# The x loads behind the first ones move to Pool's DMA queue, the stores of the results to SP's

### Which function is being tuned?

```python
def _gn(v, G=32, eps=1e-5):
    g = v.reshape(B_, H_, W_, G, C_ // G)
    m = jnp.mean(g, axis=(1, 2, 4), keepdims=True)
    s = jnp.var(g, axis=(1, 2, 4), keepdims=True)
    return ((g - m) / jnp.sqrt(s + eps)).reshape(v.shape)

out = _gn(x)
for axis in range(1, x.ndim):
    s, w = jnp.split(out, 2, axis=axis)
    out = _recon_axis(s, w, h0, h1, axis)   # upsample by 2, filter s with h0 and w with h1, add
return x + out
```

### Which lines change?

The x tiles from the 11th on, their front parts and the extra statistics data of the third and fourth image are issued from Pool's queue, in the order they had. SP's queue keeps the first loads and then stores each unit's result; behind the store of unit v it issues the residual load of unit v + 3, which waits for the store of unit v - 1. A semaphore is incremented from one queue only, so the first round of x loads has semaphores of its own (`x_first`, `extra_first`).

```diff
+        def x_landed(v):
+            return (x_first[v], 16) if v < RING else (x_loaded[v % RING], 16 * (v // RING))
...
@@ SP's queue
             for v in range(RS):
-                load_resid(v)
+                load_resid(sp, v)
             for v in range(UNITS, RING):
-                load_x(v)
-            for v in range(ALL):
-                b, u = divmod(v, UNITS)
-                if u == 0 and b + 1 < B:
-                    load_extra(b + 1)
-                if v + RING < ALL:
-                    if u == 0:
-                        for w in range(2):
-                            load_front(v + RING + w)
-                    load_x(v + RING)
-                if v >= 3 and v - 3 + RS < ALL:
-                    load_resid(v - 3 + RS)
+                load_x(sp, v)
+            load_extra(sp, 1)
+            for v in range(ALL - 1):
+                sp.wait_ge(added, RANGES * (v + 1))
+                sp.dma_start(out[v // UNITS, v % UNITS], resid[v % RS][:, :]).then_inc(stored[v % RS], 16)
+                if v >= 1 and v + 3 < ALL:
+                    load_resid(sp, v + 3)
...
             sp.wait_ge(last_stored, 4 * 16)
+            for s in range(RS):
+                sp.wait_ge(stored[s], 16 * ((ALL - 1 - s + RS - 1) // RS))
@@ Pool's queue
-            for v in range(ALL - 1):
-                pool.wait_ge(added, RANGES * (v + 1))
-                pool.dma_start(out[v // UNITS, v % UNITS], resid[v % RS][:, :]).then_inc(stored[v % RS], 16)
-            for s in range(RS):
-                pool.wait_ge(stored[s], 16 * ((ALL - 1 - s + RS - 1) // RS))
+            for v in range(ALL):
+                b, u = divmod(v, UNITS)
+                if u == 0 and b and b + 1 < B:
+                    load_extra(pool, b + 1)
+                if v + RING < ALL:
+                    if u == 0:
+                        for w in range(2):
+                            load_front(pool, v + RING + w)
+                    load_x(pool, v + RING)
```

More of the change, by code:

```diff
@@ L208, in wavelet_preact_kernel @@
         ones_ready = sem("ones_ready")
+        x_first = [sem(f"x_first{s}") for s in range(RING)]
         x_loaded = [sem(f"x_loaded{s}") for s in range(RING)]
@@ L211, in wavelet_preact_kernel @@
         front_loaded = {u: sem(f"front_loaded{u}") for u in FRONT}
+        extra_first = sem("extra_first")
         extra_loaded = sem("extra_loaded")
@@ L241, in z_count, with extra_landed @@
             return c_count(b, k, j) + (b - 1) * RANGES
+        def x_landed(v):
+            return (x_first[v], 16) if v < RING else (x_loaded[v % RING], 16 * (v // RING))
+        def extra_landed(b):
+            return (extra_first, 16 * (b + 1)) if b < 2 else (extra_loaded, 16 * (b - 1))
         def unit_of(g):
@@ L248, in hw_count, with load_x, load_front, load_extra @@
             return (b * STRIPS + n) * RANGES + j + 1
+        def load_x(queue, v):
+            if v >= RING:
+                queue.wait_ge(c_done, c_count(*divmod(v - RING, UNITS), RANGES - 1))
+            at = PRODUCT0[FRONT_RANGES] * P if v >= RING and v % UNITS in FRONT else 0
+            queue.dma_start(x_ring[v % RING][:, at:], x[v // UNITS, v % UNITS, :, at:]).then_inc(x_landed(v)[0], 16)
+        def load_front(queue, v):
+            queue.wait_ge(c_done, c_count(*divmod(v - RING, UNITS), FRONT_RANGES - 1))
+            at = PRODUCT0[FRONT_RANGES] * P
+            queue.dma_start(x_ring[v % RING][:, 0:at], x[v // UNITS, v % UNITS, :, 0:at]
+                         ).then_inc(front_loaded[v % UNITS], 16)
+        def load_extra(queue, b):
+            if b >= 1:
+                queue.wait_ge(extra_used, b)
+            queue.dma_start(x_extra[:, :], extra[b]).then_inc(extra_landed(b)[0], 16)
+        def load_resid(queue, v):
+            s = v % RS
+            if v >= RS:
+                queue.wait_ge(stored[s], 16 * (v // RS))
+            queue.dma_start(resid[s][:, :], resid_in[v // UNITS, v % UNITS]).then_inc(resid_loaded[s], 16)
         block = ctx.enter_context(nc.Block())
@@ L253, in _ @@
         def _(sp):
[L254 to L279, removed]
             for v in range(UNITS):
@@ L287, in _ @@
                     at = cut
-                sp.dma_start(x_ring[v][:, at:], x[0, v, :, at:]).then_inc(x_loaded[v], 16)
+                sp.dma_start(x_ring[v][:, at:], x[0, v, :, at:]).then_inc(x_first[v], 16)
                 if v == 1:
-                    load_extra(0)
+                    load_extra(sp, 0)
                 if v == 2:
@@ L378, in channels @@
                         pe.wait_ge(front_loaded[k], 16 * b)
-                    pe.wait_ge(x_loaded[v % RING], 16 * (v // RING + 1))
+                    pe.wait_ge(*x_landed(v))
                     if k == 0:
@@ L539, in unit_stats @@
                 if piece == (FRONT_PIECES if v >= UNITS and u in FRONT else (parts or [0])[-1]):
-                    dve.wait_ge(x_loaded[v % RING], 16 * (v // RING + 1))
+                    dve.wait_ge(*x_landed(v))
                 if piece == 1:
@@ L549, in extra_stats @@
             def extra_stats(b):
-                dve.wait_ge(extra_loaded, 16 * (b + 1))
+                dve.wait_ge(*extra_landed(b))
                 for n in range(RE):
```

### What did one profiled run look like?

How to read it: one execution, slowest core, us unless ns; L and a number is a source line. 1 busy time by engine, 2 the same in 40 slices (tenths; PEclk the granted TensorE clock), 3 DMA queues, 4 the chain that set the end, 5 groups by cost and what they waited for, 6 DMA issues and landing times.

```text
span 422.1 us, 14790 instructions; the slowest of 8 cores (413.9 to 422.1 us)
## 1 busy us (share of the span) xinstructions
PE 360.7 (85%) x6116; PEld 348.7 (83%) x6116; DVE 243.2 (58%) x535; ACT 196.2 (46%) x376; POOL 20.3 (5%) x42
## 2 busy tenths in 40 slices
PE   0000999999998989989999988999988989999996
PEld 0000988999998989989889987999988889999996
DVE  2788647997563519976555429876565412333343
ACT  0010066444445595433437694244437496554561
POOL 0000300000000000000000000000000000000000
PEclk9999999999998999999999999999999999999999
DMA  7999999999999979999999999999996473666525
GB/s 203 323 333 340 314 326 332 323 321 344 279 318 317 309 261 297 339 351 300 326 296 263 331 288 304 331 326 324 333 321 223 127 269 116 236 227 235 209 104 200
DMA packets 17922, 119.47 MB, mean 283 GB/s; under 512 B 2496, under 2 KB 3008, under 8 KB 6976
## 3 DMA queue, kind: packets, MB, share of 16 engines
q1 hardware_dynamic: 13392, 86.01, 66.4%
q0 software_dynamic: 4464, 32.51, 18.9%
HBM read 84.95 MB, written 33.55 MB: 281 GB/s over the span
## 4 chain that ended last, share of the span: by engine, by line
PE 79%; SPq 7%; issue 5%; DMA 4%; DVE 3%; ACT 1%; POOL 1%; DVEq 0%; ACTq 0%; POOLq 0%
PE ps_hw L416 51%; PE ps_c L393 27%; DMA masks_sb<-masks 4%; SPq L286 3%; DVE records L526 2%; SPq L288 2%; ACT z L479 1%; SPq L293 1%; PE ps_stat L355 0%; SPq L294 0%; POOL taps_sb L329 0%; DVE resid L657 0%; DVE z L640 0%; PE ps_stat L370 0%; POOL taps_sb L326 0%
## 5 line engine op out<-in xcount | busy, mean ns | idle before, releaser
L416 PE MATMUL ps_hw<-m_hw,z 128*64 128x112 f32 (+1 forms) x3212 | 241.4, 266 | 9.2 <-issue 8.7
L416 PEld LDWEIGHTS ps_hw<-m_hw,z 128*64 128x64 f32 (+1 forms) x3212 | 224.3, 153 | 15.5 <-issue 10.8
L479 ACT ACTIVATE z<-ps_c 64x448 f32<-64x448 f32 (+1 forms) x310 | 157.1, 507 | 156.2 <-PE ps_c L393 152.3
L657 DVE TENSOR_TENSOR resid<-ps_hw,resid 128x496 f32<-128x496 f32 (+2 forms) x160 | 99.2, 620 | 147.3 <-PE ps_hw L416 145.4
L393 PE MATMUL ps_c<-mc_full,x_ring 115*64 115x96 f32 x2816 | 142.4, 247 | 6.9 <-issue 3.7
L393 PEld LDWEIGHTS ps_c<-mc_full,x_ring 115*64 115x64 f32 x2816 | 129.9, 137 | 11.7 <-issue 10.4
L526 DVE BATCH_NORM_STATS2 records<-x_ring 128x6 f32<-128x512 f32 (+1 forms) x192 | 113.8, 636 | 11.0 <-DMA x_ring<-x 10.8
L347 POOL DMA_DIRECT2D out<-resid x31 | 16.7, 537 | 346.4 <-DVE resid L661 346.4
L355 PE MATMUL ps_stat<-shares,ones 128*128 128x18 f32 (+1 forms) x16 | 3.3, 290 | 29.8 <-DVE shares L568 29.8
L355 PEld LDWEIGHTS ps_stat<-shares,ones 128*128 128x128 f32 x16 | 2.8, 222 | 30.3 <-issue 29.8
L424 PE MATMUL ps_hw<-ones 128*128 128x128 f32 x64 | 10.5, 341 | 10.8 <-DVE records L526 10.8
(11 more groups left out here) (27 smaller groups left out, 23.9 us busy)
## 6 DMA issues: line engine op xcount, KB each, us to landing
resid<-resid_in SPq DMA_DIRECT2D x32, 1024.0 KB, 15.6
out<-resid POOLq DMA_DIRECT2D x31, 1024.0 KB, 11.6
x_ring<-x SPq DMA_DIRECT2D x18, 1408.0 KB, 12.9
x_ring<-x SPq DMA_DIRECT2D x6, 896.0 KB, 11.0
x_ring<-x SPq DMA_DIRECT2D x8, 640.0 KB, 20.0
x_extra<-extra SPq DMA_DIRECT2D x4, 1200.0 KB, 19.1
x_ring<-x SPq DMA_DIRECT2D x6, 768.0 KB, 18.6
x_ring<-x SPq DMA_DIRECT2D x8, 512.0 KB, 17.4
```

The lines of the kernel that those rows point to most:

```text
L416: mm = nc.tensor.matmul(ps_hw[g % BANKS_HW][at:at + step, i * OWN:i * OWN + N1], z[:, FIRST[j] + i, at:at + step], m_hw[:, (n + 1) % 2, :] ...
L479: ins = nc.scalar.activation(to[:, :, q, :], src[q * 64:q * 64 + 64, 0:n * CO].rearrange("p (n c) -> p n c", c=CO), ACT.Copy)
L657: ins = nc.vector.tensor_tensor(r, src[:, 0:size], r, ALU.add)
```

### How fast was the old version?

| what | value |
|---|---|
| time, median of 3 runs | 421.46 us (419.56 to 424.77) |
| the profiled execution, span of its slowest core | 422.1 us |
| spans of its 8 cores | 413.9 to 422.1 us |
| TensorE matmul busy | 360.7 us, 85% |
| VectorE busy | 243.2 us, 58% |
| ScalarE busy | 196.2 us, 46% |
| Pool busy | 20.3 us, 5% |
| moved by DMA | 119.47 MB, mean 283 GB/s |
| queue of SP and the like (q1) | 86.01 MB, 66.4% of the DMA engines' span |
| Pool's queue (q0) | 32.51 MB, 18.9% |
| chain that ended last | TensorE 79%, SP's queue 7%, issue 5%, DMA 4%, VectorE 3% |

### Did it help?

New time over old: 1.0166, so slower.

| | before | the change |
|---|---|---|
| time, median | 422.17 us (419.56 to 424.77, 4 runs) | 429.29 us (426.84 to 430.34, 4 runs) |
| ratio to before, 95% interval | | 1.0166 [1.0121, 1.0211] |
| the profiled execution, time | 424.77 us | 426.84 us |
| its slowest core, span | 422.1 us | 425.2 us |
| mean span of its eight cores | 417.5 us | 420.6 us |

The change makes the kernel slower, by 7 us at the median. The two profiles show only part of that: the profiled execution of before is the slowest of its four runs, that of the change the fastest of its four. In the mean of the eight cores the profiled span grew by 3.1 us; over all executions on record this mean span is 416.5 us before (26 executions) and 421.5 us with the change (4), so it grew by 5.0 us.

What follows compares the result with a forecast made beforehand. Behind the first 53 us TensorE was taken to bound the kernel, not waiting for the reordered queues. Gains and costs off its path summed to 0, give or take 2 us of issue gaps: 421 us, range 415 to 428 us.

Steps and rivals of the forecast that it cites:

- a sum of 0 give or take 2 us of issue gaps: Whole kernel: the change neither gains nor loses time, 0, give or take 2 us of issue gaps.
- its own issue: TensorE behind the first 53 us: its longest waits, 8.7 us in seven pieces, not waits for the reordered queues.
- 13 waits for stores: Queue that x leaves: 13 waits, 96.6 us together, held everything behind them; earlier x gives back at most part of 10.8 us.
- the two transfers behind each other in one queue: 1024 KB store, then 1024 KB residual load: 11.6 + 15.6 = 27 us, where about 33 us are there.
- x tiles land: 1408 KB x tile: lands in 12.9 us, shared with the store and residual pair as now with the store.
- its slack: VectorE: 145.4 us waiting for TensorE, only 10.8 us for x; late or early x moves this, not TensorE.
- The way named for a slower kernel: Pool's queue moves x at the store's rate, 16 us a tile instead of 12.9; near 435 us; slower by over 2%: 0.10.
- 3 us in each of 15 units: Slow x on Pool's queue: 3 us in each of five least-lead units per image, three images, VectorE's slack used up.

### Why was the prediction wrong?

The prediction was 421 us with a range of 415 to 428, a sum of 0 give or take 2 us of issue gaps. Measured were 429.29 us, 1.0166 of before.

An issue gap is a stretch in which TensorE stands and the trace names nothing that it waits for; the last part is from 310 us on, when the x tiles are all but in and mostly stores and residual loads move.

- **The step that failed: TensorE's issue waits were taken for its own.** The forecast said that TensorE does not wait for the queues whose order changes, because its longest waits were "its own issue", and put their change at 2 us at most without a reason. It named 8.7 us of them; with those at TensorE's other line they are 12.4 us on that core. These waits are code: all 55 gaps before and all 69 with the change end at the same place of a block of 256 instructions, 0.7 to 1.7 us after a 16 KB packet of code has landed, which comes through the DMA engines that move the data. With nearly all stores and residual loads left out the gaps fell from 10.2 to 0.3 us per core and the time to 410.4 us. So TensorE does wait for DMA, by a way that no wait in the program shows.
- **The main cause: the residual loads now start together with a store.** In the kernel before, the residual load of a unit waited until the store before it in its buffer had landed; with the change it is issued right behind the store of another unit, so the two start together. One wait that gives the kernel before this moment, with all queues as they were, made it 428.03 us, 1.0139 [1.0100, 1.0179] of before. Its issue gaps grew by 4.2 us per core, all of it in the last part, and its mean core span by 4.5 us. With x on Pool's queue and the stores on SP's, but the residual loads in their old order behind x on Pool's queue, the time was 422.72 us, 1.0006 [0.9971, 1.0040], and the mean core span 416.3 us. With the change's queues and the residual loads behind landings again in the last units alone, the mean core span was 419.3 us, where the change has 421.5 and the kernel before 416.5.
- **The waits for stores were read wrongly.** The forecast said that 13 waits for stores, 96.6 us, held everything behind them. Of these 91.3 us lie behind 290 us of the span, where hardly an x load is left (waits of SP's queue from 290 to 400 us):

```profile
SPq L278 <- DMA out<-resid: 91.3, 9, 11.1
SPq L257 <- PE ps_c L393: 9.8, 1, 9.8
```

Only residual loads stood behind them, and these waits kept store and residual load in good part apart: a store and a residual load were in flight together for 21% of the last part before and for 50% with the change. The code of the next block of 256 instructions landed there 2.6 us behind TensorE's step into the block before it, and 3.6 us with the change.
- **What held:** the two transfers behind each other in one queue are early enough (VectorE waits for no residual on the slowest core, on two others 8 to 9 us, and TensorE's gaps behind VectorE's adds are 0.2 us per core as before); x tiles land in 14.0 us in place of 12.9; VectorE keeps its slack, 143.5 us of waiting for TensorE in place of 145.4.
- **The way named for a slower kernel was not the one.** It was that Pool's queue moves x slowly and the time goes to 435 us. x and residuals on Pool's queue cost nothing measurable, 1.0006. The price was not worked out either: 3 us in each of 15 units are 45 us, and the forecast does not say why 14 of them reach the end.
- **What stays open.** About 2 of the 5 us of mean core span are shown to come from the last units. The other 3 us hang on the residual loads' place behind the stores in SP's queue, since with x and residual loads both on Pool's queue they are gone too; whether the moment of the residual load or its sharing of a queue with the stores makes them was not tried. Ahead of 310 us, gaps of 8.2 against 7.2 us per core are no clear difference in one profile each. How a store and a residual load that start together delay a code packet was not seen either: the traces give when a packet starts and lands, and not what it waits behind.

### What carries over to other kernels?

When a busy engine has waits that the profile puts to issue, look whether they fall at a fixed step of its instructions and end just behind a packet of the instruction queue; then they are code that comes through the DMA engines, and a change of the order of transfers can move them, even when no data is late. Moving a load to another queue also moves the moment at which it starts: ask which wait held it back, and what it will now run together with. A wait on a queue that costs nothing may be what spreads the traffic.

### What did the runs show of the hardware that was not expected?

- In the kernel before, TensorE takes a block of 256 instructions in 8.0 us ahead of 310 us and in 6.0 us behind (means), and the code of the next block lands 5.9 and 2.6 us behind the step into the block before. The traffic of stores and residual loads accounts for most of that: without them it is 2.2 us, and 1.2 us behind 310 us, where next to no data moves.
- Behind a gap of 2.15 us the granted clock was at half for 3.4 us, behind another of 2.25 us it stayed full; while TensorE worked, the eight cores together spent 41 us at half clock before and 48 us with the change.
- With stores and residual loads left out the eight cores end within 2.1 us of each other, in place of 8.2. Core by core a longer span goes with more issue gaps (correlation 0.85 over the eight cores before, 0.89 with the change), so what sets the slowest core is in good part how much code came late there.
